# Tile one-hots of a graph kernel built from 16-bit numbers and stored tile by column

### What is the reference?

```python
edge_index = jnp.stack([src, dst])
h = jnp.maximum(_layernorm(x, axis=-1), 0.0)
# layer 0: msgs = h[dst] * edge_weight[:, None]; agg = segment_sum(msgs, src, 6250)
x = x + _L0_gnn_ref(h, edge_weight, L0_gnn_weight, src, dst)   # agg @ weight.T
h = jnp.maximum(_layernorm(x, axis=-1), 0.0)
# layer 1: support = h @ weight; relu(segment_sum(support[dst] * edge_weight[:, None], src, 6250))
x = x + _L1_gnn_ref(h, L1_gnn_weight, edge_weight, edge_index)
return x
```

### What does the change do?

The one-hots of a block are stored with the tile as the outer and the column as the inner index (before: column outer, tile inner). The tile numbers of the edges are converted to 16-bit floats in a buffer of their own, and are compared with a new table of 16-bit tile numbers, which GpSimd fills with an iota among the constants. TensorE reads the 10 columns x 49 tiles of a group through a view in the old order, so that consecutive elements lie 50 elements of 16 bits apart; the results it writes have the same layout as before.

```diff
+        def hot(b, gr):
+
+            return onehot[:, bass.ds(b * OH, OH)].rearrange("p (t k) -> p k t", k=BC)[:, gr * GC:(gr + 1) * GC, :]
...
-        edge_tile = edge_loc.bitcast(F32)
+        tile_iota = carve(EP, [TILES, BC], F16)
+        edge_tile16 = carve(EP, [EC], F16)
...
+            g.iota(tile_iota, pattern=[[1, TILES], [0, BC]], base=0, channel_multiplier=0,
+                   allow_small_or_imprecise_dtypes=True).then_inc(constants, 1)
...
                     count = mm(bank[4][:, 0:GC * TILES], pick[:, bass.ds(P - 1 - gr - b * GROUPS, P)],
-                               onehot[:, bass.ds(b * OH + gr * GC * TILES, GC * TILES)],
+                               hot(b, gr),
                                start=(first and gr == 0), stop=end)
...
-                mm(at[0:EP, 0:GC * TILES], before[:], onehot[:, bass.ds(group * GC * TILES, GC * TILES)],
+                mm(at[0:EP, 0:GC * TILES], before[:], hot(b, gr),
                    start=True, stop=False)
 
-                mm(at[0:EP, 0:GC * TILES], own[:], onehot[:, bass.ds(group * GC * TILES, GC * TILES)],
+                mm(at[0:EP, 0:GC * TILES], own[:], hot(b, gr),
                    start=False, stop=False)
...
-            v.tensor_copy(edge_tile, edge_loc[:]).then_inc(prep, 1)
+            v.tensor_copy(edge_tile16, edge_loc[:]).then_inc(prep, 1)
...
             def onehots(b):
-                v.tensor_tensor(onehot[:, b * OH:(b + 1) * OH].rearrange("p (k t) -> p k t", k=BC),
-                                bcast(edge_tile[:, b * BC:(b + 1) * BC], 2, TILES),
-                                bcast(iota[0:EP, 0:TILES], 1, BC), ALU.is_equal).then_inc(onehot_ready, 1)
+                v.tensor_tensor(onehot[:, b * OH:(b + 1) * OH].rearrange("p (t k) -> p t k", k=BC),
+                                bcast(edge_tile16[:, b * BC:(b + 1) * BC], 1, TILES),
+                                tile_iota, ALU.is_equal).then_inc(onehot_ready, 1)
```

More of the change, by code:

```diff
@@ L343, in build_gnn @@
         FILLS = 17
-        CONSTANTS = 20
+        CONSTANTS = 21
         def wait_alone(eng, signal, value):
@@ L529, in _ @@
                             pattern=[[1, 2 * P - 1]], channel_multiplier=0).then_inc(constants, 1)
-            pool.wait_ge(constants, 18)
+            pool.wait_ge(constants, 19)
             g.memset(col_before[64:65, :], float(UNIT)).then_inc(constants, 1)
-            pool.wait_ge(constants, 19)
+            pool.wait_ge(constants, 20)
             g.affine_select(out=spill[:], in_=spill[:], compare_op=ALU.is_ge, fill=0.0, base=TILES,
```

### Where does the old version spend its time?

The page is one execution under the profiler, slowest core; times in us unless marked ns, Lnnn a source line. Parts: engine busy times, 40 slices in busy tenths (PEclk is TensorE's granted clock), DMA queues, the critical chain, the costliest instruction groups (busy, mean ns, idle before and its releaser), DMA issues.

```text
span 2726.0 us, 54263 instructions
## 1 busy us (share of the span) xinstructions
PE 2401.7 (88%) x17845; PEld 2090.1 (77%) x17845; DVE 1271.3 (47%) x2903; ACT 421.0 (15%) x1553; POOL 1930.7 (71%) x2009
## 2 busy tenths in 40 slices
PE   4698997589999999999999968999999999999997
PEld 1488886588788887887888857878877788877886
DVE  7799997543343433334334335333333333333332
ACT  1367665001111111111111110000000000000000
POOL 1067777677777777777777757777777777777775
PEclk8589888799999999999999989999999999999999
DMA  4322321677877778777777767777777777777776
GB/s 130 129 77 84 93 69 39 156 218 245 251 244 244 246 247 251 244 243 248 246 250 244 244 183 212 229 237 234 232 232 235 238 233 233 232 236 237 232 233 189
DMA packets 212150, 565.55 MB, mean 207 GB/s; under 512 B 41935, under 2 KB 55204, under 8 KB 212098
## 3 DMA queue, kind: packets, MB, share of 16 engines
q0 software_dynamic: 146752, 458.73, 57.0%
q1 hardware_dynamic: 54194, 95.47, 10.1%
q10 hardware_dynamic: 11152, 10.66, 1.2%
HBM read 500.61 MB, written 53.45 MB: 203 GB/s over the span
## 4 chain that ended last, share of the span: by engine, by line
POOL 31%; issue 25%; PE 19%; DMA 12%; DVE 11%; ACT 1%; DVEq 0%; POOLq 0%; ACTq 0%; SPq 0%
POOL row_ring L556 30%; PE bank L728 14%; DMA row_ring<-hidden,staged_index 10%; PE bank L746 3%; PE bank L685 2%; DVE acc L843 2%; POOL sorted_units L542 1%; DVE work L982 1%; DVE work L976 1%; DVE stats L821 1%; DVE row_ring L952 1%; DVE work L979 1%; DMA row_ring<-in_edge_weight 1%; DVE acc L1034 1%; ACT work L1217 0%
## 5 line engine op out<-in xcount | busy, mean ns | idle before, releaser
L556 POOL DMA_INDIRECT row_ring<-hidden,staged_index x1746 | 1654.1, 947 | 563.3 <-issue 511.2
L728 PEld LDWEIGHTS bank<-work,row_ring 128*128 128x128 f32 x13968 | 1671.4, 193 | 452.9 <-issue 290.7
L728 PE MATMUL bank<-work,row_ring 128*128 128x128 f32 x13968 | 1745.0, 279 | 190.9 <-DMA row_ring<-hidden,staged_index 150.7
L1026 DVE TENSOR_SCALAR work<-iota,local_row,weight 128x128 f32<-128x128 f32 x1746 | 644.3, 374 | 1259.5 <-PE bank L728 1254.5
L746 PE MATMUL bank<-wt,hid 128*128 128x512 f32 (+1 forms) x784 | 406.1, 601 | 1.7 <-DVE hid L1049 1.7
L542 POOL DMA_INDIRECT sorted_units<-row_ring,dest_now x221 | 265.0, 1199 | 192.0 <-ACT dest_now L1207 126.5
L1256 ACT COPY staged_index<-row_index 128x4 int32 (+3 forms) x412 | 78.5, 192 | 1353.2 <-PE bank L728 1352.7
L685 PE MATMUL bank<-work 125*128 125x104 f32 x1700 | 234.5, 299 | 30.7 <-ACT work L1217 17.6
L685 PEld LDWEIGHTS bank<-work 125*128 125x128 f32 x1700 | 221.4, 212 | 33.1 <-DVE work L982 18.5
L1217 ACT ACTIVATE work<-work,row_ring 125x52 f32<-125x52 f32 x850 | 203.7, 324 | 85.1 <-DVE work L976 85.1
L979 DVE TENSOR_TENSOR work<-iota,row_ring 125x1280 f32<-125x1280 f32 x85 | 126.0, 1483 | 0.0
(11 more groups left out here) (118 smaller groups left out, 472.5 us busy)
## 6 DMA issues: line engine op xcount, KB each, us to landing
row_ring<-hidden,staged_index POOLq DMA_INDIRECT x1746, 3.7
xin<-in_x SPq DMA_DIRECT2D x96, 256.0 KB, 3.6
hidden<-hid SPq DMA_DIRECT2D x96, 256.0 KB, 3.7
x<-xin SPq DMA_DIRECT2D x48, 256.0 KB, 3.7
xin<-x SPq DMA_DIRECT2D x48, 256.0 KB, 4.4
out<-xin SPq DMA_DIRECT2D x48, 256.0 KB, 3.4
acc<-zeros ACTq DMA_DIRECT2D x17, 612.5 KB
sorted_units<-row_ring,dest_now POOLq DMA_INDIRECT x221
```

Of the source, the lines that this page charges most:

```text
L556: g.indirect_dma_start(rows[j][:], None, hidden_dram[ly.n], bass.IndirectOffsetOnAxis(ap=staged_index[:, j:j + 1], axis=0))\
L728: done = mm(at[:, q * P:(q + 1) * P], rows[j][:, q * P:(q + 1) * P], sel[:, j, :], start=(first and (last or q == 0)), stop=(last and (fir ...
L1026: v.tensor_scalar(sel[:, j, :], iota[:], local_row[:, bass.ds(c, 1)], weight[:, bass.ds(c, 1)], ALU.is_equal, ALU.mult).then_inc(ly.sel_re ...
```

### What were the times without the change?

| what | value |
|---|---|
| median of 3 executions | 2734.07 us (2726.83 to 2741.17) |
| the profiled execution | 2728.11 us, span 2726.0 us |
| PE busy | 2401.7 us (88%) |
| DVE busy | 1271.3 us (47%) |
| ACT busy | 421.0 us (15%) |
| POOL busy | 1930.7 us (71%) |
| mean granted clock of TensorE | 0.955 |

### Did it help?

The kernel now needs 2.7% more time.

| | before | after |
|---|---|---|
| median | 2736.02 us (4 runs, 2726.83 to 2741.17) | 2810.32 us (4 runs, 2798.49 to 2814.99) |
| ratio | 1 | 1.0269, 95% interval 1.0226 to 1.0312 |
| span of the profiled execution | 2726.0 us | 2809.8 us |
| mean granted clock, as printed | 0.955 | 0.986 |

The forecast was 2722 us, in a range of 2704 to 2746 us. The median rose by 74 us, although the comparison became nearly as fast as forecast. The higher mean clock of the table is no gain: the trace of the kernel after has its first clock record at 202.0 us of the span (before: at 34.4 us), and the views print 1.00 where there is no record.

The account below looks back on a forecast made before the run. VectorE was taken to set the pace of the one-hot stage, with TensorE ending it after the change. From 2734 us, minus 16 us there plus 4 us for the stride, came 2722 us, range 2704 to 2746 us.

Parts of the forecast that it names:

- The comparison gets twice as fast: One-hot building on VectorE: half of 2.61 us a block, 1.3 us, saving about 21 us over 17 blocks.
- TensorE then ends the counting: Counting stage: VectorE finishes near 53 us, TensorE near 65 us instead of 76 us, or near 55 us at best.
- A counting product takes at most 0.41 us: Counting on TensorE: 490 columns take 0.41 us at the low clock, 2.04 us a block, 35 us for seventeen blocks.
- The stage: Building and counting one-hots, from 21 us to 74 us: the change was to gain 10 to 20 us there.
- Most of the stride's cost in the sort is hidden: Sort, 108 us to 450 us: strided products cost 2 us more a block, mostly hidden; 4 us allowed in all.
- The adverse case: Products four times as long: counting takes 70 us, 24 us more, sort some 36 us more, 2795 us; slower had chance 0.16.
- a granted clock of 0.53: Counting stage: read as TensorE idling between blocks; if denser work raises the clock and the stride is free, counting ends near 55 us.

### Why was the prediction wrong?

**The main cause.** TensorE reads its moving operand, the one-hots that it streams through a product column by column, with 100 bytes between consecutive columns, and a product of 490 columns then takes 0.873 us, against 0.41 us for consecutive columns at the low clock and 0.21 us at the high one. There are 255 such products, 85 in the counting and 170 in the sort. With this stride kept and the 32-bit comparison put back, the kernel took 2803.46 us (ratio 1.0246); with the 16-bit inputs kept and the stride taken away, 2733.92 us (0.999); the full change took 2810.32 us (1.0269), where the kernel before took 2736.02 us.

**The comparison gets twice as fast: right.** The prediction had the 16-bit comparison run at twice the rate. Forecast 1.3 us a block, measured 1428 ns where it was 2704 ns, and VectorE was through at 57 us (forecast 53). It argued from a 16-bit comparison that reads only one tensor; the run shows that one of two tensors gets the packed rate too. The Trainium skill's page "VectorE: DVE Perf Modes", section "What auto-detection actually checks", has the packed rate for two tensors only where every tensor is 16-bit with a step of 1 or -1. The trace agrees on both sides: 1428 ns with step 1 everywhere, and 2702 ns in the run where one 16-bit operand was repeated innermost.

**TensorE then ends the counting: right. A counting product takes at most 0.41 us: wrong.** This is the step that failed. The prediction took the stride to halve the rate at the high clock only, so that 490 columns would never take more than the 0.41 us of 1.2 GHz. They took 0.873 us, about twice that. The stride costs at both levels of the clock: 490 columns 100 bytes apart took 0.87 us in the sort at a recorded clock of 1.00, and 0.87 us at 0.50 in a run that added such products behind the counting. So 85 of them made a chain of 74.23 us instead of 35 us, and the counting ended at 104.7 us instead of 76.1 us. The stage was to give 10 to 20 us and cost 28.6 us.

**Most of the stride's cost in the sort is hidden: wrong in size.** The prediction allowed 4 us, from 2 us of extra work a block and TensorE being busy 90 of 100 us. The extra work was 10 x (0.87 - 0.21) = 6.6 us a block, 112 us in all, at the pace of the high clock. About half was still hidden, and the sort grew by 55.5 us, because a group came to 4.58 us of TensorE's own work, while the 85 groups had been starting every (440.2 - 108.5) / 84 = 3.95 us. From then on TensorE was busy 100 of 100 us and VectorE waited.

**The adverse case was named but given too little weight.** The prediction said that products four times as long would make 70 us of counting, 36 us more of sort and 2795 us. Their price and the two places were right; it came to 74 us, 55 us and 2810 us, and the sort's part was put too low. Slower had a chance of 0.16. In the kernel before, no product reads its moving columns with gaps, so its profile had no row for or against this. The Trainium skill's page "Advanced Engine Details and Errata", section "SBUF Cachelines", says that SBUF has lines of 16 bytes and that at least two accesses to a line are needed to absorb its latency. The direction agrees, and so does the flat cost beyond 16 bytes (0.86 us at 16, 0.87 us at 100). The threshold doesn't: at a recorded clock of 1.00 a product took 0.43 us at 8 bytes, which is two accesses to a line, as against 0.22 us at 4 bytes.

**The clock.** The prediction took a granted clock of 0.53 in the counting as a sign that TensorE idles between blocks, and held it possible that denser work would raise it. The reading fits the kernel before, where TensorE was busy for 27 of 50 us. But the slow reads are no dense work in this sense: in the run with added products the clock went down while TensorE was on products 16 bytes apart, and stayed at 0.50 from 120 to 140 us, with TensorE recorded as busy for 20 of 20 us. In the counting of the kernel after the view prints 1.00, but the trace has no record there, and right behind it the contiguous products kept the low pace until 202 us. The clock isn't what made the strided products slow, as they take 0.87 us at both levels.

**What the packed comparison is worth.** With the new layout read in runs of ten consecutive columns, and results written where they were, the kernel took 2718.12 us (0.9933, 0.9917 to 0.995). That this is close to the 2722 us forecast is luck: the kernel is another one, and its gain is made up otherwise. The counting ended 8 us earlier, not 10 to 20 us. The sort, which was to lose 4 us, gained 11 us: 85 groups were ranked in 421.2 - 100.3 = 321 us, against 332 us, with TensorE's clock at 1.00 where it had been 0.90 (200 to 300 us). That the clock is the reason of the shorter sort was not tried by itself. The packed comparison can be turned into a gain, but not with the order in which this change reads.

### What carries over to other kernels?

Before turning a layout round for VectorE's packed rate, look at who else reads it, and how often: here 17 comparisons saved 1.28 us each, and 255 products paid 0.46 to 0.66 us each. A matrix product like these, whose moving columns lie 16 to 100 bytes apart, should be costed at 0.82 to 0.88 us for 490 columns of 16 bits, and for 100 bytes the high clock gave no better price than the low one. It helped here to give TensorE the order in which the data lie, in runs of ten, with the reordering moved to the result, which took 0.41 us a product. Before a granted clock of 1.00 is believed, the pace of contiguous products beside it should be compared. Where the profile has no row for an access pattern, its worst plausible price belongs in the forecast with real weight.

### What did the runs show that was not expected?

- The cost of a step for the moving operand follows its distance in bytes: 0.22 us for 490 columns at 4 bytes, 0.43 us at 8 and 0.86 us at 16, then no more up to 100 bytes. As 490 x 4 bytes in 0.216 us, 490 x 8 in 0.432 us and 490 x 16 in 0.862 us are the same rate, it is as if TensorE passed over all memory between the columns at 9.1 bytes a ns. The first two were measured at a recorded clock of 1.00.
- A granted clock of 1.00 in a view can mean that there is no record. With the full change the trace's first record is at 202.0 us of the span. Up to there the ten short ranking products of a group took 1.00 us and the permutation 4.40 us, from there on 0.54 and 2.30 us. From the chain of the kernel after:

```profile
197.38 4.40 PE bank L690 x20
201.78 0.84 PE bank L671
202.62 0.87 PE bank L674
203.49 0.54 PE bank L678 x10
204.03 2.30 PE bank L690 x20
```

- In the kernel before the first record is at 34.4 us, and the counting products followed one another after 0.41 us ahead of it and after 0.21 us behind it. In the run with added products it is at 108.3 us: consecutive columns right behind the slow counting took 0.41 us until then, and the next ones, 4 bytes apart, 0.22 us. So the clock was at its low level in each of these stretches. That it was low in the whole counting of the kernel after is inferred: there is no record of a change in it, and the contiguous products right behind it have the low pace.
- With the new layout and the 32-bit comparison the first record is at 165.9 us, and there the second permutation already took 2.30 us:

```profile
162.07 4.18 PE bank L690 x20
...
167.99 0.54 PE bank L678 x10
168.53 2.30 PE bank L690 x20
```

- That accounts for its sort being shorter: its rankings started over 514.3 - 137.4 = 377 us, and over 527.0 - 137.1 = 390 us with the full change, which had five more groups at the low clock, 5 x (4.40 - 2.30 + 1.00 - 0.54) = 12.8 us out of the 13 us. Why the clock rose sooner in one execution than in the other was not tried.
